# A post-norm transformer layer on eight cores: half-width tiles in FFN's last chunk, two projection tiles in turns, and moved column sums, statistics and stores

## The chip, the cores and the metric

The kernel runs on all 8 cores of one Trainium2 chip; each core computes one sequence of 2048 positions on its own. The metric is the device time of the slowest core in microseconds. The profile shown is of one execution, on its slowest core (core 6) where no other is named.

## The reference

```python
def layer(x, wq, wk, wv, wo, weight, scale_param):         # x: (8, 2048, 4096), all float32
    q, k, v = heads(x @ wq.T, 32), heads(x @ wk.T, 8), heads(x @ wv.T, 8)   # 128 wide
    q, k = rope(q), rope(k)                                # theta 500000
    p = softmax(causal(q @ k.T / sqrt(128)))               # each k, v head serves 4 q heads
    y = layernorm(x + merge(p @ v) @ wo.T)                 # no gain, no bias, eps 1e-5
    row_scale = clip(mean(abs(weight), axis=1), 1e-8)
    out = (y @ sign(weight).T) * row_scale * scale_param   # FFN: one 4096 x 4096 product
    return layernorm(y + nan_to_num(out))
```

## The kernel before

Everything is held transposed: features on the 128 partitions, positions along the row. A product is 128 x 128 weights against up to 512 positions, and 32 of them (IC = 32 blocks of the input features) fill one PSUM bank. The code is written by hand, engine by engine; each engine runs its list in order and waits on semaphores. Five stages follow one another.

1. **Projections, phase A.** x goes to on-chip memory as bf16 in two halves of 64 KB a partition (`XT`), and 144 of the 224 tiles in `TILES` are computed: K (32 tiles), V (64 tiles `V0` to `Q0`, 256 columns wide, 32 products each) and the first 12 query heads. VectorE applies rope to K and Q tiles, and SyncE's queue stores them. Beside this the FFN weights come in, in 64 units of 1 MB (`UPOS[u]` is the tile behind which unit u stands): ScalarE takes their signs (stored as fp8), VectorE sums their absolute values (L585, L590, L592). For every four units p, TensorE turns the sums into column sums by two small products (`row_sums`, L362) behind tile `RS_AT`, in the same in-order list as the V tiles, so it waits there for `abs_out`.
2. **Attention.** 640 pairs of key blocks, p = 0 to 639 (`PAIRS`; a step below is one p). In step p TensorE does the scores of pair p, then 4 or 5 products of the remaining 80 query tiles (`MM_TO`, spread over `SPAN` = 605 steps, in the order of the tiles), then from step `FILL0` on two products of the first two Wo tiles, and then the probabilities times V of pair p - 2. ScalarE does the exponentials, GpSimd the causal masks and the normalisation by the denominators, VectorE the row sums and the rope. The last query tiles use PSUM banks 6 and 7 in turns; a tile's first product waits until the rope of the tile before it on its bank is done (`free_bank`). SyncE's list goes through the same steps: it stores a query tile when its rope is done (`SPILL_AT`), stores a block of attention output 6 steps after its last pair, loads queries two blocks ahead (`load_q`), loads the attention outputs of 28 heads (7 MB, L936 and L941) at step 576, and the first two pieces of Wo (2 MB each, L947) at step 606, over the first half of `XT[1]`, so it waits there for the last projection product.
3. **Wo and residual.** 128 tiles of 32 products of 512 columns; VectorE adds x, ScalarE squares, GpSimd sums both over the features into `S1` and `S2`. `statistics(j)` on TensorE turns the sums into mean and mean square with a matrix of 1/4096; ScalarE and VectorE make the inverse deviation of them (`inverse_std`, `variance`). The statistics 0 and 1, of the first 1024 positions, stand behind tile 64 (`STAT_C`).
4. **FFN.** Four chunks of 512 positions, q = 0 to 3, 32 tiles each: tile t = 32 q + o, 32 products against fp8 signs. Two tiles share a piece of 1 MB of signs; three buffers `SG` take turns. Per tile VectorE scales (L684), adds the residual that SyncE loads (L688, from `d_z`, 256 KB), ScalarE squares, GpSimd adds to `S1` and `S2` (L1134, L1137). The statistics of chunk q stand behind the first tile of chunk q + 1 (`STAT_D`) and wait for all sums of chunk q (`acc2_out`). In the chunk behind, VectorE normalises the tiles of chunk q one by one (L696, L698), and ScalarE's queue stores them. The results wait in 37 buffers `Z2`.
5. **Tail.** The statistics of the last chunk (`statistics(7)`) come after the last product; then VectorE normalises 21 tiles (L705, L707) and GpSimd 11 (L1142, L1144), and SyncE's and ScalarE's queues store them.

## Time and profile before

| what | value |
|---|---|
| runs shown (three), us | 3765.96, 3771.33, 4026.32 |
| median, us | 3771.33 |
| profiled execution, its own time, us | 3762.49 |
| its span on core 6, first to last instruction, us | 3760.7 |
| spans of the eight cores, us | 3745.9 to 3760.7 |
| mean granted TensorE clock, core 6 | 0.990 |

The profiled execution is 8.8 us below the median. Its own time holds 1.8 us besides the span. TensorE is busy for 3636.8 us of the span, VectorE for 1834.6, ScalarE for 1188.2 and GpSimd for 1083.1. TensorE's own line shows where it stands still: at the start, in a few places between, and behind the last product. A matmul's duration in a row (379 ns for 512 columns) holds its way through the pipeline; the time from one to the next is less, and is read from rows that merge many.

### The profile page before, as it was taken

Reading aid. Unit: us, or ns where it says so; the run is one execution under the profiler, and the core shown is the slowest. Engines: PE = TensorE matmul, PEld = TensorE weight load, DVE = VectorE, ACT = ScalarE, POOL = GpSimd, SP = SyncE. Lnnn points to the kernel's source line nnn. Section 1 sums busy time; section 2 is a strip of 40 time slices with the busy share of each in tenths; the row PEclk is TensorE's granted clock in tenths of the full one; section 3 lists DMA queues with packets and bytes.
Section 4 is the critical chain, followed back from the end, with each engine's and each line's share of the span. In section 5 each row is a group of like instructions: output and inputs, shape, how many; then the busy total and the mean of one; then the engine's idle time right before and its main releaser. Section 6 shows DMA issues by size and latency. Waiting matters only on the chain.

```text
span 3760.7 us, 58159 instructions; the slowest of 8 cores (3745.9 to 3760.7 us)
## 1 busy us (share of the span) xinstructions
PE 3636.8 (97%) x18144; PEld 1768.7 (47%) x18144; DVE 1834.6 (49%) x2807; ACT 1188.2 (32%) x1563; POOL 1083.1 (29%) x1098
## 2 busy tenths in 40 slices
PE   5999999999999999999999999999999999999995
PEld 2448864444444444444434444444444444444442
DVE  0354568866777767777641110232222246556344
ACT  0003332216777777777650000111111011211100
POOL 2100000002333333333233333333333333333334
PEclk9999999999999999999999999999999999999997
DMA  9757987754655555554346444677873357677444
GB/s 164 122 105 196 219 236 217 208 138 78 112 101 113 109 113 105 116 113 84 128 155 216 168 143 153 199 232 225 235 216 116 118 169 241 209 234 235 150 158 136
DMA packets 256844, 609.92 MB, mean 162 GB/s; under 512 B 43296, under 2 KB 96544, under 8 KB 230688
## 3 DMA queue, kind: packets, MB, share of 16 engines
q1 hardware_dynamic: 178928, 410.34, 36.3%
q0 software_dynamic: 25344, 100.67, 17.4%
q10 hardware_dynamic: 52272, 95.18, 7.3%
q8 instruction: 154, 2.52, 0.3%
q14 instruction: 146, 1.20, 0.1%
HBM read 547.37 MB, written 192.94 MB: 197 GB/s over the span
## 4 chain that ended last, share of the span: by engine, by line
PE 92%; DMA 4%; DVE 1%; POOL 1%; issue 1%; ACT 0%; SPq 0%; POOLq 0%; DVEq 0%; ACTq 0%
PE ps_p L350 17%; PE ps_s L538 12%; PE ps_p L538 12%; PE ps_s L459 12%; PE ps_p L459 12%; PE ps_s L350 7%; PE ps_s L345 2%; DMA xtb<-xt 2%; PE ps_s L412 2%; PE ps_s L413 2%; PE ps_pv L439 2%; PE ps_pv L441 2%; PE ps_pv L350 2%; PE ps_den L350 2%; DMA str<-wf_s 2%; PE ps_pv L434 1%
## 5 line engine op out<-in xcount | busy, mean ns | idle before, releaser
L350 PE MATMUL ps_p<-xtb,str 128*128 128x512 bf16 x2880 | 729.3, 380 | 0.0
L764 ACT ACTIVATE pr<-ps_s 128x1024 bf16<-128x1024 f32 x384 | 391.8, 1021 | 183.7 <-PE ps_s L413 159.3
L538 PE MATMUL ps_p<-yb,sgb 128*128 128x512 bf16 x2048 | 447.9, 379 | 0.0
L538 PE MATMUL ps_s<-yb,sgb 128*128 128x512 bf16 x2048 | 447.2, 379 | 0.0
L350 PEld LDWEIGHTS ps_p<-xtb,str 128*128 128x128 bf16 x2880 | 277.3, 98 | 307.5 <-issue 3.2
L1134 POOL TENSOR_TENSOR s<-s,z 128x512 f32<-128x512 f32 x124 | 157.7, 1272 | 558.5 <-DVE z L688 558.5
L1077 POOL TENSOR_SCALAR_AFFINE_SELECT pr<-pr 128x512 bf16<-128x512 bf16 x256 | 172.2, 673 | 503.4 <-ACT pr L760 503.1
L538 PEld LDWEIGHTS ps_p<-yb,sgb 128*128 128x128 fp8e4 x2048 | 200.5, 98 | 242.9 <-issue 2.3
L538 PEld LDWEIGHTS ps_s<-yb,sgb 128*128 128x128 fp8e4 x2048 | 200.3, 98 | 241.7
L1117 POOL TENSOR_TENSOR s<-s,zt 128x512 f32<-128x512 f32 x124 | 157.5, 1270 | 538.8 <-DVE zt L670 538.8
L808 ACT ACTIVATE sq<-zt 128x512 f32<-128x512 f32 x128 | 80.7, 631 | 726.5 <-DVE zt L670 724.4
L350 PE MATMUL ps_s<-xtb,str 128*128 128x512 bf16 x1152 | 258.1, 381 | 39.3 <-DMA xtb<-xt 39.3
L826 ACT ACTIVATE sq<-z 128x512 f32<-128x512 f32 x128 | 80.6, 630 | 629.4 <-DVE z L688 629.4
L760 ACT ACTIVATE pr<-ps_s 128x1024 bf16<-128x1024 f32 (+1 forms) x256 | 202.5, 805 | 146.8 <-PE ps_s L409 124.2
L459 PE MATMUL ps_p<-yb,wob 128*128 128x512 bf16 x1024 | 228.2, 379 | 0.0
L670 DVE TENSOR_TENSOR zt<-ps_p,zt 128x512 f32<-128x512 f32 x64 | 44.3, 692 | 372.8 <-PE ps_p L459 288.3
L459 PE MATMUL ps_p<-b,wob 128*128 128x512 bf16 x1024 | 223.8, 379 | 0.0
L1087 POOL TENSOR_TENSOR at<-pvs,rec 128x512 bf16<-128x512 f32 x128 | 166.2, 1298 | 199.6 <-ACT rec L750 199.6
L459 PE MATMUL ps_s<-yb,wob 128*128 128x512 bf16 x1024 | 223.6, 379 | 0.0
L459 PE MATMUL ps_s<-b,wob 128*128 128x512 bf16 x1024 | 223.6, 379 | 0.0
L634 DVE TENSOR_TENSOR t<-pr 128x512 bf16<-128x512 bf16 (+1 forms) x320 | 141.3, 442 | 123.4 <-ACT pr L764 76.4
L670 DVE TENSOR_TENSOR zt<-ps_s,zt 128x512 f32<-128x512 f32 x64 | 44.3, 692 | 317.5 <-PE ps_s L459 313.9
(140 smaller groups left out, 5155.1 us busy)
## 6 DMA issues: line engine op xcount, KB each, us to landing
wob<-wo_scr SPq DMA_DIRECT2D x32, 2048.0 KB, 9.5
sgb<-sg_scr SPq DMA_DIRECT2D x64, 1024.0 KB, 7.0
wvb<-wf_s SPq DMA_DIRECT2D x40, 1024.0 KB, 7.3
str<-wq_s POOLq DMA_DIRECT2D x32, 1024.0 KB, 10.5
wo_scr<-wo_s POOLq DMA_DIRECT2D x64, 512.0 KB, 8.1
zt<-xt SPq DMA_DIRECT2D x128, 256.0 KB, 7.0
z_scr<-zt ACTq DMA_DIRECT2D x128, 256.0 KB, 5.3
zl<-z_scr SPq DMA_DIRECT2D x128, 256.0 KB, 7.1
```

The source lines that it names most:

```text
L350: mm = te.matmul(bank(BANK[n]), strip(slot)[:, c * 128:(c + 1) * 128], XT[st // 2][:, c * 1024 + (st % 2) * 512:c * 1024 + (st % 2 + 1) * ...
L459: mm = te.matmul(bank(RING[t % 4]), WO[k % 2][:, c * 256 + (o % 2) * 128:c * 256 + (o % 2) * 128 + 128], x_half(t)[:, c * 1024 + ch * 512: ...
L538: mm = te.matmul(bank(RING[t % 4]), SG[(t // 2) % 3][:, c * 256 + (o % 2) * 128:c * 256 + (o % 2) * 128 + 128], Y[:, (q % 2) * 16384 + c * ...
L634: ve.tensor_add(T1[:, c0:512], first, second).then_inc(padd, 1)
L670: ve.tensor_add(ZT[t % 4][:], bank(RING[t % 4]), ZT[t % 4][:]).then_inc(z_out, 1)
L760: sc.activation(pr[:].rearrange("p (b s) -> p b s", b=2)[:, :, c0:512], ps[:].rearrange("p (b s) -> p b s", b=2)[:, :, c0:512], AF.Exp, sc ...
L764: sc.activation(pr[:], ps[:], AF.Exp, scale=ISCALE).then_inc(exp_out, 1)
L808: sc.activation(SQ[t % 2][:], ZT[t % 4][:], AF.Square).then_inc(sq_out, 1)
L1077: gp.affine_select(view, view, pattern=[[-128, 2], [1, 256]], compare_op=ALU.is_ge, fill=0.0, base=0, channel_multiplier=-1).then_inc(sel_ ...
L1087: gp.tensor_tensor(AT[g % 3][:], PVS[g % 2][:], REC[g % 2][:], op=ALU.mult).then_inc(at_out, 1)
L1117: gp.tensor_tensor(s1, s1, ZT[t % 4][:], op=ALU.add).then_inc(acc_a, 1)
L1134: gp.tensor_tensor(s1, s1, z2[:], op=ALU.add).then_inc(acc2_a, 1)
```

## The change

- **FFN's last chunk halved.** Chunk 3 is computed in two passes of 256 positions: 32 tiles with the first half of the columns, then 32 with the second, the pairs of the second pass in reverse order, so that the last four pieces of signs are used again without a load. `FT` lists all 160 tiles. The first half has its own statistics (j = 7, behind tile 128), normalisation and stores during the second; the tail (j = 8) handles 256 columns. `SG` has four buffers, loaded three pieces ahead, and the output stores use 24 semaphores in turns and one for the last 64.
- **Two projection tiles in turns.** The last two query tiles take 16 products each in turns (`MM`). After the first 16 of both, no product reads the first half of `XT[1]` any more, and TensorE signals `x_free`. SyncE loads the first two pieces of Wo at step 598 instead of 606, and the first Wo products start at step 607 instead of 614, still 56 in 28 steps.
- **Later column sums.** For p below 7 they stand 7 tiles behind their last unit instead of 3.
- **Later statistics.** Statistics 0 and 1 stand inside Wo tile 65, behind its 16th product, instead of behind tile 64.
- **SyncE's stores later.** Query tiles are stored two steps later, attention outputs 8 steps after their last pair instead of 6. The first three query loads stand two tiles earlier, at `NTA - 5`.

```diff
--- before.py
+++ after.py
 RS_AT = {}
 for _p in range(16):
-    RS_AT.setdefault(UPOS[4 * _p + 3] + 3, []).append(_p)
+    RS_AT.setdefault(UPOS[4 * _p + 3] + (7 if _p < 7 else 3), []).append(_p)
...
+MM = [(NTA + m // IC, m % IC) for m in range(NM - 2 * IC)]
+for _c in (0, 16):
+    for _n in (NT - 2, NT - 1):
+        MM += [(_n, _c + k) for k in range(16)]
 DONE_AT = {}
 for _p in range(NP):
-    for _k in range((MM_TO[_p - 1] if _p else 0) // IC, MM_TO[_p] // IC):
-        DONE_AT.setdefault(_p, []).append(NTA + _k)
+    for _n, _c in MM[MM_TO[_p - 1] if _p else 0:MM_TO[_p]]:
+        if _c == IC - 1:
+            DONE_AT.setdefault(_p, []).append(_n)
+XFREE_STEP = [p for p in range(NP) if MM_TO[p] >= NM - IC][0]
...
-FILL0 = 614
+FILL0 = 607
 NFILL = 28
...
+FT = [(q, o, 0, 512) for q in range(3) for o in range(32)]
+FT += [(3, o, 0, 256) for o in range(32)]
+FT += [(3, 2 * (15 - i) + k, 256, 256) for i in range(16) for k in range(2)]
+NFT = len(FT)
...
+SG_LOADS = [m for m in range(80) if not 64 <= m < 68]
+SG_PAIR = [FT[2 * m][1] // 2 for m in range(80)]
+SG_SLOT = [p % 4 for p in SG_PAIR]
...
-STAT_D = {0: (2,), 32: (3,), 64: (4, 5), 96: (6,)}
+STAT_D = {0: (2,), 32: (3,), 64: (4, 5), 96: (6,), 128: (7,)}
 FIRST = (0, 1, 2, 4)
-SECOND = (3, 5, 6, 7)
+SECOND = (3, 5, 6, 7, 8)
+
+PARTS = [(0, 0, 512), (1, 0, 512), (2, 0, 512), (3, 0, 256), (3, 256, 256)]
...
-    ld_sg = ring("ld_sg", 3)
+    ld_sg = ring("ld_sg", 4)
...
-    st_out = ring("st_out", NZ2)
-
+    st_out = ring("st_out", 24)
+    st_last = sem("st_last")
+
+    x_free = sem("x_free")
...
                 if c1 == IC:
                     mm.then_inc(proj_mm, 1)
+                elif n == NT - 1 and c1 == 16:
+                    mm.then_inc(x_free, 1)
...
                 for m in range(MM_TO[p - 1] if p else 0, MM_TO[p]):
-                    n, c = NTA + m // IC, m % IC
+                    n, c = MM[m]
                     if c == 0:
...
-                wo_part(t, NFILL if t < 2 else 0, IC)
-                for j in STAT_C.get(t, ()):
-                    statistics(j)
-            for t in range(128):
-                q, o = t // 32, t % 32
+                if t - 1 in STAT_C:
+                    wo_part(t, 0, 16)
+                    for j in STAT_C[t - 1]:
+                        statistics(j)
+                    wo_part(t, 16, IC)
+                else:
+                    wo_part(t, NFILL if t < 2 else 0, IC)
+            for t, (q, o, c0, w) in enumerate(FT):
...
                 for c in range(IC):
-                    mm = te.matmul(bank(RING[t % 4]),
-                                   SG[(t // 2) % 3][:, c * 256 + (o % 2) * 128:c * 256 + (o % 2) * 128 + 128],
-                                   Y[:, (q % 2) * 16384 + c * 512:(q % 2) * 16384 + (c + 1) * 512],
+                    mm = te.matmul(bank(RING[t % 4])[:, 0:w],
+                                   SG[SG_SLOT[m]][:, c * 256 + (o % 2) * 128:c * 256 + (o % 2) * 128 + 128],
+                                   Y[:, (q % 2) * 16384 + c * 512 + c0:(q % 2) * 16384 + c * 512 + c0 + w],
                                    start=(c == 0), stop=(c == IC - 1))
...
-                if n == NTA - 3:
+                if n == NTA - 5:
...
-            for p in range(NP + 8):
-                if p in SPILL_AT:
-                    spill(SPILL_AT[p])
-                if p - 6 in END_AT:
-                    g = END_AT[p - 6]
+            for p in range(NP + 9):
+                if p - 2 in SPILL_AT:
+                    spill(SPILL_AT[p - 2])
+                if p - 8 in END_AT:
+                    g = END_AT[p - 8]
...
-                if p == SPAN + 1:
-                    sy.wait_ge(proj_mm, NT)
+                if p == XFREE_STEP + 1:
+                    sy.wait_ge(x_free, 1)
                     sy.wait_ge(st_wo, 1024)
...
+                m = t // 2 + 3
+                if t == 0:
+                    sy.wait_ge(wo_mm, 128)
+                    for k in (2, 3):
+                        sy.dma_start(out=SG[k][:], in_=d_sg[k]).then_inc(ld_sg[k], 16)
+                elif t % 2 == 0 and m in SG_LOADS:
+                    sy.wait_ge(ff_mm, t)
+                    sy.dma_start(out=SG[SG_SLOT[m]][:], in_=d_sg[SG_PAIR[m]]).then_inc(ld_sg[SG_SLOT[m]], 16)
```

The rest of the diff gives the same operations a width (`[:, c0:c0 + w]`), in `statistics`, `variance`, `inverse_std`, the FFN loops of all engines and the tail.

Three places in the order of the instructions. First TensorE in the V stage, at the column sums of p = 3 (`absp1`; `ps_...` are PSUM banks, `wvb` the V weights, `xtb` is x). Before:

```order
L345 MATMUL ps_den<-wvb0,xtb0 128x256 x32
L345 MATMUL ps_p0<-wvb0,xtb0 128x256 x32
L345 MATMUL ps_s0<-wvb0,xtb0 128x256 x64
L345 MATMUL ps_s1<-wvb0,xtb0 128x256 x32
L362 MATMUL ps_p1<-onec,absp1 128x1
L363 MATMUL ps_p1<-onec,absp1 128x1
L345 MATMUL ps_s1<-wvb0,xtb0 128x256 x32
```

After:

```order
L382 MATMUL ps_p0<-wvb0,xtb0 128x256 x32
L382 MATMUL ps_s0<-wvb0,xtb0 128x256 x64
L382 MATMUL ps_s1<-wvb0,xtb0 128x256 x64
L382 MATMUL ps_pv<-wvb0,xtb0 128x256 x32
L382 MATMUL ps_den<-wvb0,xtb0 128x256 x32
L382 MATMUL ps_p0<-wvb0,xtb1 128x256 x32
L401 MATMUL ps_p1<-onec,absp1 128x1
L402 MATMUL ps_p1<-onec,absp1 128x1
```

The column sums of p = 3 stood between tile 68 and tile 69 (both on `ps_s1`); now these two run on, and the sums come four tiles later, behind tile 72, the first on `xtb1`.

Then SyncE's queue in the second half of attention (`wob` are the Wo pieces, `qt` the query buffers, `q_scr<-pesp` a stored query tile, `at_scr<-at` a stored attention output). Before:

```order
L924 DMA at_scr<-at2 128x512 [waits at_out]
L924 DMA at_scr<-at0 128x512 [waits at_out]
L874 DMA q_scr<-pesp1 128x512 [waits rope_out]
L867 DMA qt1<-q_scr 128x512 [waits score_mm,st_rob1]
L924 DMA at_scr<-at1 128x512 [waits at_out]
L874 DMA q_scr<-pesp0 128x512 [waits rope_out]
L867 DMA qt2<-q_scr 128x512 [waits score_mm,st_rob0]
L867 DMA qt0<-q_scr 128x512 [waits score_mm,st_rob1]
L924 DMA at_scr<-at2 128x512 [waits at_out]
L867 DMA qt1<-q_scr 128x512 [waits score_mm,st_rob0]
L947 DMA wob0<-wo_scr 128x8192 [waits proj_mm,st_wo]
L947 DMA wob1<-wo_scr 128x8192
```

After:

```order
L978 DMA at_scr<-at2 128x512 [waits at_out]
L921 DMA qt1<-q_scr 128x512 [waits score_mm,st_rob1]
L978 DMA at_scr<-at0 128x512 [waits at_out]
L928 DMA q_scr<-pesp1 128x512 [waits rope_out]
L1001 DMA wob0<-wo_scr 128x8192 [waits x_free,st_wo]
L1001 DMA wob1<-wo_scr 128x8192
L978 DMA at_scr<-at1 128x512 [waits at_out]
L921 DMA qt2<-q_scr 128x512 [waits score_mm,st_rob0]
L921 DMA qt0<-q_scr 128x512 [waits score_mm,st_rob1]
L921 DMA qt1<-q_scr 128x512 [waits score_mm,st_rob0]
L928 DMA q_scr<-pesp0 128x512 [waits rope_out]
L978 DMA at_scr<-at2 128x512 [waits at_out]
```

The Wo loads stood behind the query load of step 606; now they stand ahead of the loads of steps 600, 602 and 606, and wait for `x_free` instead of `proj_mm`.

Last TensorE in the FFN's last chunk (`sgb` the signs, `yb` the input, `oned` the matrix of the statistics). Before:

```order
L538 MATMUL ps_p<-yb,sgb 128x512 x64
L538 MATMUL ps_s<-yb,sgb 128x512 x64
L538 MATMUL ps_p<-yb,sgb 128x512 x32
L512 MATMUL ps_pv<-s,oned 128x512
L514 MATMUL ps_den<-s,oned 128x512
L538 MATMUL ps_p<-yb,sgb 128x512 x32
L538 MATMUL ps_s<-yb,sgb 128x512 x64
```

After, at the start of the chunk:

```order
L585 MATMUL ps_p<-yb,sgb 128x512 x64
L585 MATMUL ps_s<-yb,sgb 128x512 x64
L585 MATMUL ps_p<-yb,sgb 128x256 x32
L555 MATMUL ps_pv<-s,oned 128x512
L557 MATMUL ps_den<-s,oned 128x512
L585 MATMUL ps_p<-yb,sgb 128x256 x32
L585 MATMUL ps_s<-yb,sgb 128x256 x64
```

After, between the two halves:

```order
L585 MATMUL ps_s<-yb,sgb 128x256 x64
L585 MATMUL ps_p<-yb,sgb 128x256 x32
L555 MATMUL ps_s<-s,oned 128x256
L557 MATMUL ps_s<-s,oned 128x256
L585 MATMUL ps_p<-yb,sgb 128x256 x32
L585 MATMUL ps_s<-yb,sgb 128x256 x64
```

Where 32 tiles of 512 columns followed the statistics, 64 of 256 columns stand now, and a new pair of statistics products, 256 wide, behind the first tile of the second half.

## Rows read from the trace of the kernel before

**Rows 1.** The page, part 1: engine, busy us (share of the span), instructions.
```profile
PE 3636.8 (97%) x18144; PEld 1768.7 (47%) x18144; DVE 1834.6 (49%) x2807; ACT 1188.2 (32%) x1563; POOL 1083.1 (29%) x1098
```

**Rows 2.** The cores: span and mean granted TensorE clock.
```profile
core 1: 3757.9 us, clock 0.988
...
core 3: 3748.1 us, clock 0.989
...
core 6: 3760.7 us, clock 0.990
```

**Rows 3.** Timeline, core 6, V stage: start us, us, what, [idle before <-releaser].
```profile
413.82 3.64 DVE L590 TENSOR_REDUCE red<-str 128x256 f32<-128x2048 f32 x1 [16.02 <-DMA str<-wf_s]
...
418.25 0.56 PE L362 MATMUL ps_p<-onec,absp 128*128 128x1 f32 x2 [8.79 <-DVE absp L592]
```

**Rows 4.** Windows, V stage: us, busy by engine, granted clock, DMA share, GB/s.
```profile
415.00:420.00 5.00, 1.75 (x9) 1.53 (x10) 4.90 (x3) 3.41 (x5) 0.00 (x0) 0.50 0.79 163
420.00:425.00 5.00, 5.00 (x39) 4.09 (x38) 1.88 (x3) 0.63 (x2) 0.00 (x0) 0.80 0.94 274
```

**Rows 5.** Timeline of TensorE, core 6, second half of attention.
```profile
1855.26 0.38 PE L412 MATMUL ps_s<-qt,kt 128*128 128x512 bf16 x1 [4.92 <-DMA qt<-q_scr]
```

**Rows 6.** Timeline, core 6, the end of the kernel.
```profile
3702.64 7.93 PE L538 MATMUL ps_s<-yb,sgb 128*128 128x512 bf16 x36
...
3715.32 1.56 PE L512 MATMUL ps_pv<-s,oned 128*128 128x512 f32 x2 [4.75 <-POOL s L1137]
...
3718.74 0.60 ACT L782 ACTIVATE vari<-ps_pv 128x512 f32<-128x512 f32 x1 [5.59 <-PE ps_den L514]
...
3721.74 0.69 DVE L705 TENSOR_TENSOR z<-z,ps_pv 128x512 f32<-128x512 f32 x1 [1.61 <-ACT ps_den L788]
...
3750.18 1.27 POOL L1144 TENSOR_TENSOR z<-z,tr 128x512 f32<-128x512 f32 x1
3750.33 0.69 DVE L707 TENSOR_TENSOR z<-z,ps_den 128x512 f32<-128x512 f32 x1
```

**Rows 7.** Groups by form, 300 to 420 us: busy us, mean ns | idle.
```profile
L592 DVE TENSOR_TENSOR absp<-absp,red 128x256 f32<-128x256 f32 x11 | 4.7, 426 | 1.1
```

**Rows 8.** Chain that ended last, two pieces: start us, us, what.
```profile
434.61 13.97 PE ps_s L345 x128
...
3682.95 13.81 PE ps_p L538 x64
```

**Rows 9.** Timeline of TensorE, core 6, statistics of the third FFN chunk.
```profile
3494.59 1.02 PE L512 MATMUL ps_pv<-s,oned 128*128 128x512 f32 x2
...
3496.31 1.89 PE L538 MATMUL ps_p<-yb,sgb 128*128 128x512 bf16 x8
```

**Rows 10.** Windows, core 1, V projections.
```profile
470.00:510.00 40.00, 37.95 (x310) 30.92 (x309) 23.40 (x11) 15.16 (x18) 0.00 (x0) 0.96 0.95 258
```

**Rows 11.** Timeline of TensorE, core 6, steps 593, 597 and 606 of attention.
```profile
1869.41 1.03 PE L350 MATMUL ps_p<-xtb,str 128*128 128x512 bf16 x4
...
1876.48 1.03 PE L350 MATMUL ps_p<-xtb,str 128*128 128x512 bf16 x4
...
1890.46 0.38 PE L412 MATMUL ps_s<-qt,kt 128*128 128x512 bf16 x1 [0.31 <-ACT pr L760]
```

**Rows 12.** Timeline of VectorE, core 6, last operation of the rope of tile 221.
```profile
1869.16 0.69 DVE L576 TENSOR_TENSOR pesp<-tmp,ps_p 128x512 bf16<-128x512 f32 x1
```

**Rows 13.** Timeline of SyncE's queue, core 6, the first two Wo loads.
```profile
1893.33 0.81 SPq L947 DMA_DIRECT2D wob<-wo_scr  x2
```

**Rows 14.** Windows, core 6: Wo loads, then the third and fourth FFN chunk.
```profile
1900.00:1905.00 5.00, 3.80 (x18) 1.37 (x18) 3.32 (x7) 3.84 (x5) 2.54 (x3) 1.00 1.01 403
3270.00:3495.00 225.00, 225.00 (x1035) 102.03 (x1034) 129.93 (x195) 43.66 (x70) 78.65 (x64) 1.00 0.75 226
3495.00:3711.00 216.00, 215.57 (x996) 97.44 (x994) 85.45 (x126) 21.35 (x34) 76.09 (x62) 1.00 0.41 137
```

More of the change, by code:

```diff
@@ L146 @@
 NORM_AT = {}
-for _q in range(3):
+for _q in range(4):
     for _o in range(32):
@@ L280, in build_nc @@
             pa = part.enter_context
-            SG = [pa(nc.sbuf_tensor(f"sgb{j}", [128, IC * 256], FP8)) for j in range(3)]
+            SG = [pa(nc.sbuf_tensor(f"sgb{j}", [128, IC * 256], FP8)) for j in range(4)]
         al(nc.sbuf_tensor("hold_wo", [128, 2 * IC * 256], BF16))
@@ L309, in mean_of, with z2_part, sum_columns @@
     def mean_of(j):
-        return bank(STATS[j][1][0])
+        return bank(STATS[j][2][0])[:, 0:STATS[j][1]]
     def rstd_of(j):
-        return bank(STATS[j][1][1])
+        return bank(STATS[j][2][1])[:, 0:STATS[j][1]]
+    def z2_part(part, o):
+        q, c0, w = PARTS[part]
+        return Z2[(32 * q + o) % NZ2][:, c0:c0 + w]
+    def sum_columns(t):
+        q, o, c0, w = FT[t]
+        return S1[:, c0:c0 + w], S2[:, c0:c0 + w]
     with nc.Block() as block:
@@ L544, in _ @@
                     statistics(j)
-            statistics(7)
+            statistics(8)
         @block.vector
@@ L997, in _ @@
                         sy.dma_start(out=SG[k][:], in_=d_sg[k]).then_inc(ld_sg[k], 16)
-            for t in range(128):
-                q, o = t // 32, t % 32
+            for t, (q, o, c0, w) in enumerate(FT):
                 if t < 4:
```

154 lines of the change are left out of this document (82 added, 72 removed).

## The prediction, made before the changed kernel ran

> **What bounds the kernel now.** I read the page's busy times first: TensorE works 97% of the span [rows 1], so an edit pays only where TensorE stands still, or behind its last product. Next the cores [rows 2]: the time is the slowest core's, and core 3 is 12.6 us ahead of core 6 with the same program, so part of the time is waits that some cores have and others not. Then the timeline of TensorE, for its idle time core by core, and the windows for the granted clock and the transfers. Five places stand out.
>
> (a) The first 140 us, loading x; untouched here.
> (b) The V projections. On core 6 TensorE stands still for 8.79 us at 418.25 us, ahead of the column-sum products of L362, because VectorE's sum of |weights| (413.82 to 417.5 us) had waited 16.02 us for a weight load [rows 3]. The granted clock is 0.50 in 415 to 420 us and 0.80 in the next 5 us [rows 4]. Core 1 loses 2.05 us at its own place, core 3 nothing.
> (c) At 1855.26 us, 4.92 us for a query load behind the 7 MB of attention outputs [rows 5].
> (d) The end of attention, from 1889 to 1944 us, where no wait is over 1.4 us.
> (e) The tail. The last product ends at 3702.64 + 7.93 = 3710.57 us, the span at 3760.7: 50.1 us [rows 2, 6].
>
> **The tail (last chunk halved).** Today, 11.2 us pass from the last product to VectorE's first normalisation at 3721.74. Then 21 tiles of two operations run on VectorE to 3751.02 (its last row starts at 3750.33, 0.69 long), and 11 tiles on GpSimd to 3751.45 [rows 6]. The stretch from there to the end of the span, 9.3 us, I leave as it is. With 256 columns:
> - A VectorE add of 256 f32 took 426 ns [rows 7], one of 512 took 0.69 us: 0.26 us less. The cadence today is 29.28 us / 42 operations = 0.697 us, so 0.697 - 0.26 = 0.437 us, times 42 = 18.3 us (was 29.3).
> - GpSimd's 22 operations go from 2.64 us a tile to an estimated half, 11 x 1.4 = 15.4 us: VectorE stays the last. No GpSimd row has 256 columns; if they cost as much as now, the tail keeps 29 us and this gain of 11 is gone.
> - Ahead of the normalisation: 2 VectorE operations (-0.5), 2 GpSimd adds at half of 1.27 (-1.3), statistics products, whose stretch from 3715.32 to ScalarE's start at 3718.74 is 3.4 us (-1.7), and four short operations (-1.0): 11.2 - 4.5 = 6.7 us.
> Tail: 6.7 + 18.3 + 9.3 = 34.3, so **-15.8 us**. Bounds: -4.5 (normalisation not shorter at all) and -25 (everything halves).
>
> **What the halves cost on TensorE.** 64 tiles of 32 products of 256 columns replace 32 tiles of 512. In the V stage 128 such products took 13.97 us, 109.1 ns each; 64 of 512 columns take 13.81 us, 215.8 ns each [rows 8]. So 2048 x 0.1091 = 223.5 against 1024 x 0.2158 = 221.0: **+2.5 us**. The V stage has the same shapes with bf16 weights where these are fp8; bounds 0 and +5.
>
> The Trainium skill, "TensorE: Matmul & The Clock Gate", section "The mechanism", says that a weight load overlaps a running matmul only when its row group differs; here every load takes all 128 rows. By that rule each product would be load plus stream, far over 109 ns, and the change would be a large loss. The trace disagrees: the V stage has a load per product as well and keeps 109.1 ns.
>
> One more pair of statistics comes in, 256 wide. A 512-wide pair takes 3496.31 - 3494.59 = 1.72 us [rows 9], so +0.9. The statistics of chunk 2 wait behind the first half tile: the sums of a full tile are ready 4.75 us after its last product [rows 6], the idle time at 3715.32. The tile that covers them now lasts 6.9 us and then 32 x 0.109 = 3.5: a new wait of 1.3 us. At tile 128 the tile before is a half one, its chain is about 2 us shorter and hidden. Together **+2.2 us** (0.9 to 6).
>
> Queued behind: VectorE does two 256-wide and two 512-wide operations per tile, about 2.5 us of 3.5; four PSUM banks give TensorE three tiles of slack. Transfers are a rival, below.
>
> **Column sums four tiles later.** On core 6 the sums were ready just ahead of 418.25. TensorE had stopped at 418.25 - 8.79 = 409.46; four V tiles more are the 13.97 us of [rows 8], so it arrives at 423.4 and waits for nothing. On core 6 the later ones had no wait; those up to p = 6 are moved by 14 us while TensorE comes at most 10.7 us earlier, so they stay covered. The ones from p = 7 on are not moved: that TensorE doesn't meet them is what rival 1 doubts. Core 6 gets back 8.79 us and the clock: 1.75 us at 0.50 and 5 us at 0.80 are 1.9 us. That makes 3760.7 - 10.7 = 3750.0. But the slowest is then another: core 1 gets back 40 - 37.95 = 2.05 us and 40 x 0.04 = 1.6 us [rows 10], so 3757.9 - 3.7 = 3754.2. The slowest core gains **-6.5 us** (bounds: 0, the waits only move on; -10.7).
>
> **End of attention.** Today no Wo product runs from step 605 to 613, TensorE's last step with projections being 604; the scores of step 606, head 30's third query block, are at 1890.46 [rows 11]. Now the 14 of steps 607 to 613 go into that stretch, and steps 635 to 641 have none. Both stretches run at about 1.4 to 1.5 us a step, with and without Wo products, so ScalarE's exponentials and GpSimd's masks set the pace more than TensorE. The most it can give is 14 x 0.216 = 3.0 us; I take **-1.0**. The two halves in turns add nothing, 64 products stay 64. A new wait is possible where the last tile takes its bank: VectorE's rope of the tile before ends at 1869.16 + 0.69 = 1869.85, and the bank is wanted 3 products into the step that starts at 1869.41, at 1870.1 [rows 11, 12]. It fits by 0.2 us; at most +0.5.
>
> What it may cost is on the queue of SyncE. The 4 MB of Wo are issued at 1893.33 today [rows 13] and in step 597 now, 1876.5 us [rows 11] plus 0.6. At the 403 GB/s of 1900 to 1905 us [rows 14] they end 10.4 us later, with 2 us of start at about 1889.6. The query load of step 606 stands behind them and is wanted at 1890.46: **+0.5 us**, bounds 0 and the 4.92 us that the 7 MB cost at 1855.26 [rows 5]. The Wo products wait for those 4 MB at step 607, after 1891: they are there.
>
> **At nothing:** the statistics inside tile 65, as no core waits for them there now (VectorE, ScalarE and GpSimd hide them); the later stores of SyncE, whose order around (c) stays the same, so that wait stays as it is; the first query loads two tiles earlier; the fourth weight buffer, unless transfers run short.
>
> **Sum** against the profiled execution's own 3762.49: -15.8 + 2.5 + 2.2 - 6.5 - 1.0 + 0.5 = -18.1, so 3744.4. The median of the three runs shown is 3771.33, the lowest 3765.96: 8.8 and 3.5 above the profiled one. The new kernel will be measured in such runs too; I add 6: **3750 us**, some 0.5% below the median. Own range 3740 to 3762.
>
> **Rivals.**
> 1. *The waits of (b) only move.* The chain load, sum, load is bound by transfers, and TensorE meets it later. For: the DMA share is 0.95 there [rows 10]. Against: core 3 runs through with the same loads. Price: the 6.5 us, 3757.
> 2. *Stores bound the tail.* Rows of 1 KB instead of 2 KB; if a packet costs the same, the stores take no fewer packets than now, and of the 11 us of normalisation some 6.5 stay: 3757.
> 3. *Query load behind Wo*, the 4.9 us in full: 3755.
> 4. *Slower than before: transfers of the first half.* A tile of 3.49 us needs 0.13 MB of z, 0.52 of weights and 0.26 of stores: 263 GB/s, where chunk 3 now asks 137 at a share of 0.41 and chunk 2 has 226 at 0.75 [rows 14]. If the cores together can't go above R, the 29.4 MB take 29.4/R: break-even, 18 us lost in 111.7, is R = 227. Were R 200 GB/s, for smaller rows, the half would take 147 us: +35, so 3785. Against: at 226 the share is 0.75 and TensorE has no wait; 263 would be some 0.85.
> 5. *Weight loads not hidden at 256 columns.* Each product would be 0.098 + 0.107 us, 2048 x 0.096 = +197 us, about 3947. The V stage speaks against it. This is what the skill's rule above would make.
>
> **How the numbers follow.** Forecast 0.65; rival 1, 0.12; rival 2, 0.10; rival 3, 0.07; rival 4, 0.05; rival 5, 0.01. The first three rivals add up to at most 15 us and stay below 3766. Range 3737 to 3766: its upper end takes in those three, its lower end -25 in the tail or the whole -10.7 at (b). About what a measurement tells from no change is 2%, 75 us: below 3696 nothing in the sums reaches, 0.01; above 3847 only rival 5 and mishaps, 0.02; within, 0.97.
>
> **What would show it.** In the new profile: no wait over 1 us ahead of the column sums on any core, granted clock 1.00 at 415 to 425 us; 128 half products in about 14 us; a wait of 1 to 2 us at the statistics behind tile 96, none at tile 128; VectorE's last normalisation about 25 us after TensorE's last half tile; the query wait near 1850 us still there, 5 to 10 us; at most 1 us at step 606. The prediction is wrong if TensorE waits for weights or VectorE for z in the last chunk, or if the span's tail is over 40 us.

## The result and the profile after

| | before | changed |
|---|---|---|
| lowest run, us | 3765.96 | 3753.60 |
| profiled execution: own time, us | 3762.49 | 3754.11 |
| its slowest core and span, us | core 6, 3760.7 | core 2, 3752.6 |
| ratio, with its 95% interval | | 0.9966 (0.9954 to 0.9979) |

Executions in which one half of the chip had a visibly lower clock are left out of the ratios, here and below, though a few mild ones stayed in the ratios of single experiments, which is why those are read by their profiles too. The experiments ran on three chips, on which the kernel before has medians of 3762.3, 3767.8 and 3761.1 us; each ratio is taken with the kernel before on its own chip. A profile is one execution of each kernel, and the kernel before has only the one shown above.

The change is worth 0.34%, 12.8 us of about 3768, where 0.5% was forecast; by the 2% rule that is no change. The two profiled executions are only 8.4 us apart, since the one before was a quick one of its kind. The busy times first, then the cores (compare [rows 1, 2]):

```profile
PE 3626.0 (97%) x18872; PEld 1870.4 (50%) x19172; DVE 1859.4 (50%) x2936; ACT 1193.9 (32%) x1598; POOL 1081.2 (29%) x1162
```

```profile
core 1: 3740.3 us, clock 0.992
core 2: 3752.6 us, clock 0.989
core 3: 3742.8 us, clock 0.990
```

The fastest and the slowest core are still 12.3 us apart (14.8 before), although the waits for the column sums are gone. To see where the time went, each core's span is cut at the starts of its first score product and of its last denominator product, and the eight cores are averaged (the last two columns are TensorE's waits for the query load near 1850 us and for that of step 606):

```
mean of 8 cores, us      first score  attention  behind it   near 1850  step 606
before                         843.5     1090.8     1819.3        7.26      0
changed                        842.9     1094.7     1807.9        9.14      3.00
slowest core, before (6)       854.2     1087.9     1818.5        4.92      0
slowest core, changed (2)      845.0     1098.6     1808.9       10.29      3.95
```

Behind the attention 11.4 us are gained (11.1 forecast). In the attention 3.9 us are lost (0.5 to be gained forecast). Ahead of it the mean gains only 0.6 us. On the slowest core, which is what the forecast is about, the three stretches change by -9.2, +10.7 and -9.6 us, where -6.5, -0.5 and -11.1 were forecast: nearly all that is missing is in the attention. The timeline of TensorE on core 2 has both query waits, the second of which is new, and the statistics of chunks 2 and 3 behind half tiles:

```profile
1852.57 0.58 PE L451 MATMUL ps_s<-qt,kt 128*128 128x512 bf16 x1 [10.29 <-DMA qt<-q_scr]
...
1892.26 0.59 PE L451 MATMUL ps_s<-qt,kt 128*128 128x512 bf16 x1 [3.95 <-DMA qt<-q_scr]
...
3495.46 1.10 PE L555 MATMUL ps_pv<-s,oned 128*128 128x512 f32 x2 [1.25 <-POOL s L1192]
...
3609.04 0.60 PE L555 MATMUL ps_s<-s,oned 128*128 128x256 f32 x2
```

The windows of core 2 (columns as in [rows 4]): the V stage at full clock, the two query waits, and the two halves of the last chunk:

```profile
415.00:420.00 5.00, 5.00 (x49) 4.47 (x47) 2.91 (x1) 2.45 (x3) 0.00 (x0) 1.00 1.05 277
420.00:425.00 5.00, 5.00 (x49) 4.51 (x46) 3.65 (x2) 2.44 (x3) 0.00 (x0) 1.00 1.02 174
1825.00:1845.00 20.00, 17.17 (x86) 8.13 (x86) 12.28 (x25) 13.74 (x19) 7.02 (x9) 1.00 0.97 291
...
1850.00:1855.00 5.00, 2.43 (x6) 0.87 (x7) 0.02 (x1) 1.02 (x1) 0.00 (x0) 0.50 0.60 209
1855.00:1860.00 5.00, 5.00 (x20) 2.10 (x19) 1.26 (x3) 2.27 (x3) 0.00 (x0) 0.73 0.00 0
...
1880.00:1885.00 5.00, 4.95 (x27) 2.46 (x26) 2.81 (x8) 3.16 (x5) 1.47 (x2) 1.00 0.99 318
1885.00:1890.00 5.00, 3.31 (x19) 1.48 (x16) 3.55 (x7) 4.82 (x8) 1.39 (x2) 1.00 0.96 386
1890.00:1895.00 5.00, 2.74 (x7) 1.02 (x8) 4.61 (x9) 1.20 (x2) 2.46 (x3) 0.69 0.39 135
3490.00:3602.00 112.00, 110.75 (x1000) 97.89 (x999) 68.04 (x125) 15.06 (x34) 44.19 (x62) 1.00 0.82 232
3602.00:3718.00 116.00, 116.00 (x1062) 103.88 (x1060) 56.37 (x133) 14.91 (x36) 45.92 (x66) 1.00 0.59 185
```

TensorE idles 1.25 of 112 us in the first half of the chunk and nothing in the second: transfers at a share of 0.82 hold nothing up. Each query wait costs clock as well: TensorE is granted 0.50 of its full speed (1.2 of 2.4 GHz) in the 5 us in which the long one ends, 0.73 in the next 5, and 0.69 in the 5 in which the short one ends.

SyncE's queue on core 2 has what stands ahead of the second wait: the 4 MB of Wo, and the three query loads of which step 606 needs one:

```profile
1875.38 0.80 SPq L1001 DMA_DIRECT2D wob<-wo_scr  x2
...
1878.08 10.26 SPq L921 DMA_DIRECT2D qt<-q_scr  x3
```

Two pieces of the chain of work that ended last, and the timeline of the tail, both of core 2 (compare [rows 8, 6]):

```profile
3641.51 6.99 PE ps_s L585 x64
...
3711.38 7.00 PE ps_s L585 x64
```

```profile
3721.49 1.19 PE L555 MATMUL ps_pv<-s,oned 128*128 128x256 f32 x2 [3.13 <-POOL s L1192]
...
3725.78 0.42 DVE L751 TENSOR_TENSOR z<-z,ps_pv 128x256 f32<-128x256 f32 x1 [1.18 <-ACT ps_den L835]
3726.22 0.72 POOL L1196 TENSOR_TENSOR z<-z,tm 128x256 f32<-128x256 f32 x1 [4.99 <-ACT tr L837]
...
3742.61 0.73 POOL L1198 TENSOR_TENSOR z<-z,tr 128x256 f32<-128x256 f32 x1
...
3743.44 0.42 DVE L753 TENSOR_TENSOR z<-z,ps_den 128x256 f32<-128x256 f32 x1
```

The last product ends at 3721.49 - 3.13 = 3718.36 us. From there 7.4 us pass to the first normalisation, 18.1 to the end of the last (3743.44 + 0.42), 8.7 to the end of the span: 34.2 us.

### The profile page after: what moved, and what is told of

It is laid out like the page before. It is cut to its first block, busy times and chain, and to the rows that moved or that the text cites. A ratio compares the mean times of both kernels' runs of the same rounds, so it can differ in the third digit from the quotient of the medians.

```text
span 3752.6 us, 60873 instructions; the slowest of 8 cores (3740.3 to 3752.6 us)
## 1 busy us (share of the span) xinstructions
PE 3626.0 (97%) x18872; PEld 1870.4 (50%) x19172; DVE 1859.4 (50%) x2936; ACT 1193.9 (32%) x1598; POOL 1081.2 (29%) x1162
## 3 DMA queue, kind: packets, MB, share of 16 engines
q14 instruction: 152, 1.25, 0.1%
## 4 chain that ended last, share of the span: by engine, by line
PE 93%; DMA 3%; DVE 1%; issue 1%; ACT 1%; POOL 0%; SPq 0%; DVEq 0%; ACTq 0%; POOLq 0%
PE ps_p L387 16%; PE ps_s L585 12%; PE ps_s L498 12%; PE ps_p L585 12%; PE ps_p L498 12%; PE ps_s L387 7%; PE ps_s L382 3%; PE ps_s L452 2%; PE ps_s L451 2%; PE ps_pv L478 2%; PE ps_pv L480 2%; PE ps_pv L387 2%; PE ps_den L387 2%; DMA xtb<-xt 2%; PE ps_pv L473 1%
## 5 line engine op out<-in xcount | busy, mean ns | idle before, releaser
L387 PE MATMUL ps_p<-xtb,str 128*128 128x512 bf16 x2822 | 719.8, 381 | 4.0
L585 PE MATMUL ps_p<-yb,sgb 128*128 128x512 bf16 (+1 forms) x2529 | 448.9, 336 | 1.6
L585 PE MATMUL ps_s<-yb,sgb 128*128 128x512 bf16 (+1 forms) x2529 | 448.2, 336 | 1.6
L585 PEld LDWEIGHTS ps_p<-yb,sgb 128*128 128x128 fp8e4 x2560 | 250.6, 98 | 194.6 <-issue 2.3
L585 PEld LDWEIGHTS ps_s<-yb,sgb 128*128 128x128 fp8e4 x2560 | 250.4, 98 | 192.9
L1189 POOL TENSOR_TENSOR s<-s,z 128x512 f32<-128x512 f32 (+1 forms) x155 | 163.1, 1052 | 551.4 <-DVE z L736 551.4
L880 ACT ACTIVATE sq<-z 128x512 f32<-128x512 f32 (+1 forms) x160 | 87.1, 545 | 623.9 <-DVE z L736 595.0
```

The source lines that it names most:

```text
L387: mm = te.matmul(bank(BANK[n]), strip(slot)[:, c * 128:(c + 1) * 128], XT[st // 2][:, c * 1024 + (st % 2) * 512:c * 1024 + (st % 2 + 1) * ...
L585: mm = te.matmul(bank(RING[t % 4])[:, 0:w], SG[SG_SLOT[m]][:, c * 256 + (o % 2) * 128:c * 256 + (o % 2) * 128 + 128], Y[:, (q % 2) * 16384 ...
L1189: gp.tensor_tensor(s1, s1, z2, op=ALU.add).then_inc(acc2_a, 1)
```

## The experiments

Theory at this point: the tail behaves as forecast, and what is missing was lost in the attention, by two query loads that stand in SyncE's queue behind large loads. Rivals: the halves cost more than is seen, the later stores delay something, the moved column sums gain nothing.

### One part of the change at a time

**Only the halves.** The changed kernel with everything else put back (the order of the projections, the column sums, the places of statistics, stores and loads, Wo from step 614).

```diff
-    RS_AT.setdefault(UPOS[4 * _p + 3] + (7 if _p < 7 else 3), []).append(_p)
+    RS_AT.setdefault(UPOS[4 * _p + 3] + 3, []).append(_p)
...
-FILL0 = 607
+FILL0 = 614
```

> The changed kernel with only the halved last chunk; column sums, statistics 0 and 1, projection order, Wo loads and stores as before. If the tail term of the prediction holds by itself: from the last denominator product to the end of the span 11 to 12 us less than before on every core (1807.6 instead of 1819.0 on core 0 of the profiles), one wait of 1.26 us behind the first half tile, and the slowest core about 11 us under the kernel before (ratio 0.997). The waits ahead of the column sums are still there on some cores (up to 9 us). Rival (halves and the other edits depend on each other, or transfers of the last chunk suffer): less than 8 us.

Measured: best runs 3748.4, 3748.7 and 3755.6 us, where the kernel before on the same chip had 3758.0 at best. The ratio, 0.9994 (0.996 to 1.0028), is of runs up to 3785 and leaves it open. The profile, of the run of 3748.7, doesn't: behind the attention 1806.8 us (12.5 less than before), attention 1091.3, the wait near 1850 7.80, none at step 606. Waits for the column sums are back on four cores, up to 3.38 us. So the halves are nearly the whole of the gain, and behind the attention all of it.

**Only the later column sums,** in the kernel before.

```diff
-    RS_AT.setdefault(UPOS[4 * _p + 3] + 3, []).append(_p)
+    RS_AT.setdefault(UPOS[4 * _p + 3] + (7 if _p < 7 else 3), []).append(_p)
```

> The kernel before with only the column sums of p below 7 four tiles later. If those waits are simply gone: no wait over 1 us ahead of them on any core, slowest core 5 to 8 us less than before (ratio 0.998 to 0.9985). If removing them brings the cores closer together and so makes their 7 MB loads meet: the query wait near 1850 us rises from 7.3 us (mean of eight cores before) to about 9 us, as in the changed kernel (9.3), and part of the gain is lost. If the later stores of SyncE are what makes that wait longer: it stays at 7.3 here.

Measured: ratio 0.999 (0.998 to 1.0), nine runs from 3756.7 to 3760.7. No core waits for the sums any more, and the first score product comes at 840.5 us instead of 843.5; but the attention lasts 1093.6 instead of 1090.8, with a wait near 1850 of 8.88 us instead of 7.26. The kernel with only the halves has the old sums too and ran on the same chip; against it (842.5, 1091.3 and 7.80 us) 2.0 us are gained ahead of the attention and 2.3 lost in it. So in the profiles the gain was handed back. The executions as wholes leave some of it: of the runs with no core under a clock of 0.987 the median falls from 3761.6 to 3758.2 us, 3.5, and the mean of the cores' spans from 3752.3 to 3751.3. The cores reach the first score product within 5 us of each other, where they were 17 us apart.

**Without the turns and the early Wo products.**

```diff
-MM = [(NTA + m // IC, m % IC) for m in range(NM - 2 * IC)]
-for _c in (0, 16):
-    for _n in (NT - 2, NT - 1):
-        MM += [(_n, _c + k) for k in range(16)]
+MM = [(NTA + m // IC, m % IC) for m in range(NM)]
...
-FILL0 = 607
+FILL0 = 614
...
-                if p == XFREE_STEP + 1:
-                    sy.wait_ge(x_free, 1)
+                if p == SPAN + 1:
+                    sy.wait_ge(proj_mm, NT)
```

> The changed kernel with the last two projection tiles in order, Wo loaded behind the last projection at step 606 and its first products from step 614, as before. Theory (the query load of step 606 stands behind 4 MB of Wo, which costs more than the earlier products give): the wait of 1.7 to 4.3 us at step 606 is gone, from the first score to the last denominator product the mean over the cores falls from 1094.7 us to 1091.5 to 1093, and the kernel is 2 to 4 us faster than the changed one (ratio 0.9955 to 0.996 against before). Rival (the loss of 3.9 us in attention comes from elsewhere, such as the later stores): that stretch stays at 1094 or more.

Measured: best runs 3745.2, 3746.0 and 3747.0 us; the ratio of 1.0014 (0.998 to 1.0049) is again that of runs up to 3791, and does not settle it. In the profile no core waits at step 606, and the attention lasts 1090.5 us, 4.2 less than in the changed kernel. Of these, 3.00 are the wait at 606; the wait near 1850, ahead of everything that this edit touches, is shorter as well (7.58 us mean instead of 9.14). So this part of the change costs some 3 us. On the same chip the runs agree: the mean of the cores' spans, with no core under a clock of 0.987, is 3740.0 us here (three runs) and 3742.8 in the next experiment (five), which has the turns and the early products.

Core 1 of this profile has a wait for the column sums that are not moved:

```profile
604.63 0.35 PE L396 MATMUL ps_p<-onec,absp 128*128 128x1 f32 x2 [2.22 <-DVE absp L634]
```

**The stores and the first query loads at their old places.**

```diff
-            for p in range(NP + 9):
-                if p - 2 in SPILL_AT:
-                    spill(SPILL_AT[p - 2])
-                if p - 8 in END_AT:
-                    g = END_AT[p - 8]
+            for p in range(NP + 8):
+                if p in SPILL_AT:
+                    spill(SPILL_AT[p])
+                if p - 6 in END_AT:
+                    g = END_AT[p - 6]
```

> The changed kernel with SyncE's stores and first query loads where they were before. Theory (their place costs and gives nothing): attention stretch within 1 us of the changed kernel's 1094.7, query wait near 1850 us still about 9 us in the mean, wait at step 606 still 2 to 4 us. Rival (later stores lengthen the query wait at 1850 us): that wait falls to about 7.3 us and the stretch to 1092.5.

Measured: ratio 0.9975 (0.9951 to 1.0), best runs 3747.7 to 3752.3. On cores 2 to 7 of the profile (0 and 1 have a clock of 0.983 and are left out) the attention lasts 1095.1 us (changed kernel 1094.7); the two query waits are 8.72 and 2.47 on the mean of the eight (8.76 and 3.19 without those two). The later stores neither cost nor give anything that shows.

### The two query waits

**Wo's second piece behind the query load.**

```diff
                     for k in range(2):
-                        sy.dma_start(out=WO[k][:], in_=d_wo[k]).then_inc(ld_wo[k], 16)
+                    sy.dma_start(out=WO[0][:], in_=d_wo[0]).then_inc(ld_wo[0], 16)
+                if p == 616:
+                    sy.dma_start(out=WO[1][:], in_=d_wo[1]).then_inc(ld_wo[1], 16)
```

> The changed kernel, but only the first of Wo's two pieces (2 MB) is loaded at step 598, the second at step 616, behind the query load that step 606 needs. Theory (the wait at step 606 is the place of this query load in SyncE's queue, behind 4 MB of Wo): the wait at 606 falls from 1.7 to 4.3 us to under 1 us on every core, attention lasts 3 us less than in the changed kernel (mean of the cores from the first score product to the last denominator product 1091.7 instead of 1094.7), time 3749 to 3753. Rival (the cause is the traffic of the other cores and not the place in the queue, or Wo's first products from pair 607 cost in another way): the wait at 606 stays within 1 us of what it was, time 3753 to 3758. A second rival: the second piece lands too late for the products behind the attention, which would show as a wait behind step 640 of its own.

Measured: ratio 0.9948 (0.9931 to 0.9966), 3748.2 to 3752.8 us, attention 1092.3. The wait at 606 is gone on all eight cores, that near 1850 is as it was (9.01 mean); nothing waits for the second piece. Core 2 in the timeline of TensorE:

```profile
1849.57 0.59 PE L451 MATMUL ps_s<-qt,kt 128*128 128x512 bf16 x1 [9.80 <-DMA qt<-q_scr]
1885.80 0.38 PE L451 MATMUL ps_s<-qt,kt 128*128 128x512 bf16 x1 [0.31 <-ACT pr L806]
```

The releaser at step 606 is ScalarE again, with the 0.31 us of [rows 11]. So the load behind which the query stood was the cause. The edit also takes 2 MB off every core's traffic at that time; that it is the place in the queue is told by the order of landing in the changed kernel. On its core 2 the second Wo piece, issued at 1875.75 us, lands after 15.6 us, at 1891.4; the three query loads, issued at 1878.1, 1881.4 and 1888.0, land after 13.9, 11.0 and 4.7 us, at 1892.0, 1892.4 and 1892.7, one behind the other and all behind Wo.

**The 7 MB of attention outputs in seven pieces,** one every third step.

```diff
-                    sy.dma_start(out=Y[:, 0:16 * 1024].rearrange("p (c s) -> p c s", c=16),
-                                 in_=d_at[0:16, :, 0:1024].rearrange("c p s -> p c s")).then_inc(ld_b[0], 16)
...
+                if p >= H1_STEP + 2 and (p - H1_STEP - 2) % 3 == 0 and (p - H1_STEP - 2) // 3 < 7:
+                    k = (p - H1_STEP - 2) // 3
+                    sy.dma_start(out=Y[:, 4 * k * 1024:4 * (k + 1) * 1024].rearrange("p (c s) -> p c s", c=4),
+                                 in_=d_at[4 * k:4 * (k + 1), :, 0:1024].rearrange("c p s -> p c s")
+                                 ).then_inc(ld_b[0 if k < 4 else 1], 16)
```

> The changed kernel, but the 7 MB of the attention's outputs are loaded not in two transfers at step 576, but in seven of 1 MB, one every 3 steps, so that query loads get between them. Theory (the wait near 1850 us is a query load's place in the same queue behind 7 MB): the wait near 1850 vanishes (under 1 us instead of 9.1 mean), the clock does not fall there, and attention is 9 us shorter: mean 1085 to 1087, time 3743 to 3748. What speaks against: the 7 MB end later, Wo's pieces stand behind them and the wait at 606 may grow from 3 to 6 us, then time 3748 to 3752. Rival (the rate of all transfers of eight cores together is what makes the query load late, not its place): the wait only moves or splits, attention stays at 1092 to 1095, time 3753 to 3758.

All seven wait for the stores of the 28 heads, where the first transfer waited for those of 16. Measured: ratio 0.9927 (0.9906 to 0.9947), 3741.4 to 3743.0 us. The wait near 1850 is gone on all cores, the attention lasts 1082.9 us, 11.8 less than in the changed kernel: the 9.1 of the wait and the clock behind it. The wait at 606 stays at 3.16 us mean; core 4 has the longest:

```profile
1879.58 0.59 PE L451 MATMUL ps_s<-qt,kt 128*128 128x512 bf16 x1 [5.15 <-DMA qt<-q_scr]
```

**Both, and the statistics of chunk 2 one tile later.**

```diff
-STAT_D = {0: (2,), 32: (3,), 64: (4, 5), 96: (6,), 128: (7,)}
+STAT_D = {0: (2,), 32: (3,), 64: (4, 5), 97: (6,), 128: (7,)}
```

> The changed kernel with seven pieces of the attention's outputs, with Wo's second piece at step 616 and with the statistics of the third chunk asked for behind tile 97 instead of tile 96. Theory: both query waits go (9.1 and 3.0 us mean) and the new wait behind the first half tile (1.25 us) too; attention 1082 to 1084 us, the part behind it 1806.7 instead of 1807.9, time 3738 to 3745, ratio to before 0.992 to 0.995. Rival (the waits belong to the chip's transfer rate): time 3750 to 3756.

Measured: ratio 0.9923 (0.9901 to 0.9945), runs of 3734.1, 3736.1, 3739.6 and 3743.7 us, attention 1081.1, behind it 1805.7. No core has a query wait; on core 2, step 606 comes 19 us earlier than in the changed kernel:

```profile
1873.38 0.38 PE L451 MATMUL ps_s<-qt,kt 128*128 128x512 bf16 x1 [0.31 <-ACT pr L806]
```

**The same without the turns and the early products** (the diffs of the third experiment, the seven pieces and tile 97).

> The changed kernel without the turns of the last projection tiles and without Wo's products from pair 607 (so Wo is loaded only behind the attention's steps, as before), with the outputs in seven pieces and the statistics behind tile 97. Theory: nothing stands ahead of the query load of step 606, so the wait near 1850 goes (7.6 us mean in the kernel without turns) and none comes at 606: attention 1082 to 1084, time 3737 to 3742. Against the version with Wo in one piece it tells whether the turns and the early products are worth anything once no query load waits: same time within 1 us if they are not, 3 us or more slower here if they are.

Measured: ratio 0.9927 (0.9901 to 0.9952), runs of 3734.3, 3745.5 and 3746.9 us; attention 1081.3, behind it 1805.4. Both agree with the last kernel within 0.3 us. The profiles give the turns and early products no worth where no load waits behind them. The runs leave it open by a little: the last kernel's median is 3737.8 us, but the mean of the cores' spans is only 1.5 us apart (3731.9 and 3733.4), and the two ratios overlap.

**The seven pieces in the kernel before,** nothing else.

> The kernel before, with nothing changed but the load of the 7 MB of the attention's outputs: seven transfers of 1 MB, one every 3 steps from 576. Theory (the wait near 1850 is the query load's place behind 7 MB): it goes on all cores, attention lasts 1081 to 1083 us on the mean of the cores instead of 1090.8, and the waits for the column sums stay (0 to 9 us by core), so that the slowest core ends at 3748 to 3753; time 3750 to 3755, ratio to before 0.996 to 0.998. Rival (the changed kernel's own moves are what makes this load matter): ratio 0.999 to 1.001.

Measured: ratio 0.9979 (0.9968 to 0.999), attention 1081.3 us, 9.5 less, and no query wait on any core. The loss was there before the change, and could be had back without it. The mean span falls by 10.8 us from profile to profile, of which some is the difference of two executions: of the runs on this chip with no core under a clock of 0.987 it falls from 3753.0 to 3744.8, by 8.2, near the 7.9 of the ratio. The waits for the column sums are still there (3.22 us on core 1).

**And with the later column sums.**

> As the last one, and with the column sums of the first seven V parts asked for four steps later, as in the changed kernel. It asks where the gain of the later column sums went (3 us mean at the first score product, all given back in the attention, where the wait near 1850 grew from 7.3 to 8.9 us). Theory (given back in that wait, since the cores load their 7 MB at nearly the same time): with the load split nothing takes it back, attention stays at the other's 1081 to 1083, and the mean span is 2 to 3 us shorter than the other's, the slowest core's 4 to 7 us. Rival (given back elsewhere in the attention): the mean spans of the two agree within 1 us.

Measured: ratio 0.9965 (0.9951 to 0.9979), five runs from 3746.8 to 3750.1, median 3748.2 (a sixth, the profiled one of 3770.9, is left out: its cores 2 and 3 have a clock of 0.982); the last kernel had six from 3749.9 to 3758.1, median 3754.9. That is 6.7 us for the slowest core, and for the mean of the cores' spans in these runs 3741.5 against 3744.8, 3.3 us. The attention of the other six cores in the profile is 1082.2 us. In the kernel before, with the load unsplit, the same edit gave 3.5 and 1.0 us. The full worth of the later sums shows once the query wait can't take it back.

**Only the statistics behind tile 97,** in the changed kernel.

> The changed kernel, but the statistics of the third chunk are asked for behind tile 97 and not 96, one tile (3.5 us) later. Theory: TensorE's wait of 1.25 us behind the first half tile, for GpSimd's last sum of that chunk, goes, and nothing else moves: from the last denominator product to the end 1806.6 instead of 1807.9, time 1 us below the changed kernel's, 3752 to 3757. Rival (GpSimd's queue is late by more than one half tile, or the sums of chunk 2 then hold up those of chunk 3): the wait stays or a new one comes, 1808 or more.

Measured: ratio 0.9971 (0.9949 to 0.9993), median of the eight runs in it 3748.9 us. The statistics have no idle time ahead of them, here core 0:

```profile
3477.76 6.06 PE L585 MATMUL ps_p<-yb,sgb 128*128 128x256 bf16 x54
3483.66 1.02 PE L555 MATMUL ps_pv<-s,oned 128*128 128x512 f32 x2
```

Behind the attention 1806.0 us without cores 4 and 5 (clock 0.983), 1.9 less: the 1.25 us and a rest of 0.6 that is within what the cores differ by.

## Why the prediction was right and where it was wrong

3750 was forecast and 3754 measured, inside the range, but this nearness is in part luck. The sum itself said 3744.4 for a profiled execution, and that took 3754.11, in the midst of the runs that the ratio is made of (3753.60 to 3758.47). The 6 us that were added for the runs beyond the profiled one covered more than half of that miss. Of the drop of 18.1 us 12.8 came by the ratio, and 8.4 between the two profiled executions. By its steps:

- **Tail: right.** 34.3 us forecast, 34.2 measured; its parts 6.7, 18.3 and 9.3 came out at 7.4, 18.1 and 8.7. GpSimd's 256-wide operation, which no row had shown, takes 0.72 us, and rival 2 (stores) is refuted by the last 8.7 us.
- **Half products: right.** 6.99 us for 64, 109.2 ns each, with fp8 weights as with bf16. Rival 5 is refuted. The Trainium skill, "TensorE: Matmul & The Clock Gate", section "The mechanism", says that a weight load overlaps only where the row group differs, and in the same section also names the background weight buffer as a place into which a load may run ahead. The first does not describe these products: each has a load of all 128 rows, and it is hidden. Whether the second is the reason, no run here shows.
- **Transfers of the first half (rival 4): did not come.** 232 GB/s at a share of 0.82 (263 at some 0.85 had been worked out), TensorE without a wait but the one for the statistics.
- **Statistics: right.** 1.3 us of new wait forecast, 1.25 measured on core 2, none at tile 128.
- **Column sums: the mechanism right, alone only half the size.** The waits are gone on every core of the changed kernel, and with the query wait out of the way the later sums give the slowest core 6.7 us (6.5 forecast). Alone they gave 0.1%, some 4 us, with an interval that reaches to no change. What took the gain back was not a wait in the V stage but the next one down the line. Rival 1 did not come in the changed kernel, but it is not refuted: the sums from p = 7 on, which are not moved, kept TensorE 2.22 us at 604.63 us in the kernel without turns (core 1) and 2.13 us at 606.08 in the one with seven pieces (core 7).
- **"So that wait stays as it is" (the query wait near 1850): wrong.** It grew from 7.26 to 9.14 us mean, and from 4.92 on the slowest core before to 10.29 on the slowest after. The step counted the order in SyncE's queue, and not how fast the 7 MB ahead of the query come in.
- **The query load behind Wo: mis-sized.** +0.5 us was taken out of 0 to 4.92; it is 3.00 us mean (1.68 to 4.30) on every core, 3.95 on the slowest, and the clock at 0.69 for 5 us on top. Rival 3, given 0.07, is what happened in most of its size. The term used one rate, 403 GB/s of [rows 14], and had the 4 MB land 12.4 us after their issue; core 2 shows 318 and 386 GB/s, and its second piece landed after 15.6 us.
- **End of attention: -1.0 forecast, nothing measured.** The attention of the kernels with and without turns and early products agrees within 0.2 us where no query load waits.
- **A sum of the rivals.** The first three were said to add up to at most 15 us and to stay below 3766. Their prices are 6.5, 6.5 and 4.4 us, together 17.4, so 3767: the range was a little too narrow by its own terms.

The steps that failed are thus the two query loads. On the slowest core of the profiles they are worth 5.4 us (4.92 to 10.29) and 3.5 us (0.5 forecast, 3.95 measured). The attention's whole miss there is 11.2 us, with the 1.0 us of the early products and a rest of 1.3 in it, in which the lower clock falls. The gap of the whole is 10.0 us, since the stretch ahead of the attention did 2.7 us better than forecast and that behind it 1.5 worse. By the ratio the gap is 5.3 us; no profile of the runs in it tells how it divides.

Why one rate was wrong for both loads can be read from the DMA issues of the window around them (size, us from issue to landing). Core 6 before, from which the rates of the prediction came, and core 2 after:

```profile
yb<-at_scr SPq DMA_DIRECT2D x1, 4096.0 KB, 14.5
...
yb<-at_scr SPq DMA_DIRECT2D x1, 3072.0 KB, 22.0
```

```profile
yb<-at_scr SPq DMA_DIRECT2D x1, 4096.0 KB, 17.6
...
yb<-at_scr SPq DMA_DIRECT2D x1, 3072.0 KB, 27.0
```

In the execution before, core 6 issued these loads from 1831.46 us on and its neighbour, core 7, from 1815.46: core 7's were down at 1837.3 us, and core 6 had the rest of the time to itself. After, cores 2 and 3 issued theirs 2.1 us apart. The later column sums let the cores run in step, and neighbours then load together. This last sentence is a reading of rows, not an experiment: no run here set the distance of two cores, and the kernel without turns, which has the later sums too, had its neighbours 6.4 us apart and a wait of only 7.58 us. What speaks for it stands in the last section.

## What to carry to other kernels

A load that is moved ahead of a small one in the same queue is priced by the time that everything ahead of the small one takes to land. Here the 3 MB behind 4 MB took from 21.3 to 28.0 us to land, by core and kernel, so look at the slowest landing on any core and not at the one of the core under study. Cut a large prefetch into pieces, with room for the small loads between them: here seven pieces instead of two shortened the attention by 9 to 12 us, as much as the change gave. And a wait removed early in the kernel is only earned if the next one down the line doesn't grow: compare the stretches between fixed points on all cores, not only the waits that the edit aims at.

The best kernel of this study is the changed one with the 7 MB in seven pieces, Wo's second piece at step 616 and the statistics at tile 97: 0.9923 of the kernel before (0.9901 to 0.9945), 3734.1 us in its best run. The seven pieces alone have 0.9927, which that interval does not tell from it.

## What the runs showed of the hardware that was not expected

**A load takes longer when the neighbouring core loads at the same time; with other cores no such relation shows.** Over eight kernels with the unsplit load (64 loads of the 3 MB piece) its time to landing goes with how far apart in time the core and its neighbour (0 and 1, 2 and 3, 4 and 5, 6 and 7) issue:

```
distance, us        loads   mean us from issue to landing
under 3                22   25.9
3 to 6                 30   24.9
6 to 12                10   24.1
over 12                 2   21.7
correlation: -0.64 with the neighbour, -0.16 to 0.09 with any other pairing
```

These times are counted from each core's own first instruction; that the cores start together is taken for granted, as no row shows it. By kernel, the mean of the four distances goes with the mean wait near 1850 us:

```
kernel                 distance, us   wait near 1850, us
before                          8.2                 7.26
without turns                   6.4                 7.58
only the halves                 5.2                 7.80
Wo's second piece later         3.8                 9.01
old stores                      3.6                 8.72
changed                         3.1                 9.14
only the column sums            2.8                 8.88
statistics at tile 97           2.3                 8.96
```

The three with the longest distances have the three shortest waits. This is a relation in eight executions and not an experiment.

The profile of the kernel with the statistics at tile 97 has the sharpest case. Cores 4 and 5, at a lower clock by then, issued the load some 24 us behind all others and 0.4 us apart, and still had the long times, when the loads of the other six were all but down; core 4's DMA issues:

```profile
yb<-at_scr SPq DMA_DIRECT2D x1, 4096.0 KB, 17.4
yb<-at_scr SPq DMA_DIRECT2D x1, 3072.0 KB, 28.0
```

The Trainium skill, "HBM Reference", section "Specifications (TRN2)", says that the two cores of such a pair share the bandwidth of their memory, and that a core alone gets more than one whose neighbour streams too. The trace agrees in direction: 380 GB/s on core 6 before, nearly alone, in 1835 to 1850 us, against 307 on core 2 after in 1827 to 1842, as long behind its issue. The two rows:

```profile
1835.00:1850.00 15.00, 15.00 (x79) 7.26 (x77) 8.67 (x19) 10.45 (x14) 3.97 (x6) 1.00 1.04 380
```

```profile
1827.00:1842.00 15.00, 14.89 (x77) 7.22 (x76) 8.61 (x19) 10.44 (x14) 4.02 (x6) 1.00 1.00 307
```

**The later of two neighbours has the longer load.** In all 32 pairs of these eight kernels the core that issued later waited longer for the 3 MB than its neighbour: in the changed kernel 27.2 against 24.2 us with 2.4 us between them (cores 0 and 1), in the case above 28.0 against 24.3 with only 0.4 us between them. Over all pairs the difference is 0.1 to 3.8 us. Taken in any other pairing of the cores, the later one has the longer time in only 15 to 24 of 32. Whether a core's load is long because the core is later, or the core is later because its transfers were the slower ones before, no run here tells.
